# First layer: feed-forward chunks four slots ahead of the heads, weights unpacked by quarters, mask of the maxima on VectorE

**Profile.** The page is one execution under the profiler, slowest core; times in us unless marked ns, Lnnn a source line. Parts: engine busy times, 40 slices in busy tenths (PEclk is TensorE's granted clock), DMA queues, the critical chain, the costliest instruction groups (busy, mean ns, idle before and its releaser), DMA issues. The chain is left out here.

```text
span 393.1 us, 7419 instructions; the slowest of 8 cores (385.8 to 393.1 us)
## 1 busy us (share of the span) xinstructions
PE 339.8 (86%) x2831; PEld 220.8 (56%) x2831; DVE 314.6 (80%) x575; ACT 213.4 (54%) x368; POOL 190.9 (49%) x116
## 2 busy tenths in 40 slices
PE   5929799999899999989788998787868969989994
PEld 2413235555355545556356876565746858767883
DVE  5587865799989855987878789999999892978764
ACT  4632474586557566744466675554545852556321
POOL 6354474375538447541546454444345663667000
PEclk9985559989889999999999999998989999999999
DMA  7676640000001112110213221112222242242000
GB/s 193 208 214 187 173 148 2 2 3 2 1 3 36 73 40 70 55 57 2 82 61 108 82 82 56 55 53 85 85 84 86 90 156 85 90 159 96 2 0 27
DMA packets 15919, 30.36 MB, mean 77 GB/s; under 512 B 2137, under 2 KB 11227, under 8 KB 15884
## 3 DMA queue, kind: packets, MB, share of 16 engines
q1 hardware_dynamic: 15884, 29.89, 24.6%
HBM read 28.02 MB, written 1.84 MB: 76 GB/s over the span
## 5 line engine op out<-in xcount | busy, mean ns | idle before, releaser
L1243 POOL TENSOR_TENSOR a_pn<-a_ex,a_pn 128x768 f16<-128x768 f32 x16 | 26.3, 1642 | 60.3 <-DVE a_pn L1526 60.3
L86 PE MATMUL bank<-s_xT,b_wffn 128*128 128x512 f16 x192 | 51.6, 412 | 3.9 <-DVE b_g L984 3.9
L538 POOL TENSOR_TENSOR b_pT<-b_ex,b_pT 128x1280 f16<-128x1280 f32 x16 | 42.0, 2626 | 19.7 <-ACT b_pT L388 18.1
L1129 POOL TENSOR_TENSOR s_w<-s_stage_pieces,s_w 128x1600 f16<-128x1600 f32 (+2 forms) x13 | 39.6, 3046 | 15.7 <-ACT s_w L1120 15.1
L799 ACT ACTIVATE b_ex<-bank 128x512 f32<-128x512 f32 (+1 forms) x48 | 23.4, 523 | 31.1 <-PE bank L596 29.7
L86 PE MATMUL bank<-s_wv,s_xT 128*128 128x128 f16 x384 | 26.3, 230 | 14.6 <-DVE a_qq L1499 14.6
L376 POOL TENSOR_TENSOR b_hT<-b_gp,b_hT 128x512 f16<-128x512 f32 x15 | 20.9, 1394 | 35.1 <-ACT b_hT L805 35.1
L86 PE MATMUL bank<-s_xo,s_w 128*128 128x256 f16 x300 | 35.2, 273 | 0.0
L86 PEld LDWEIGHTS bank<-s_wv,s_xT 128*128 128x128 f16 x384 | 23.9, 103 | 16.0 <-DVE a_qq L1499 15.8
L887 DVE TENSOR_REDUCE b_nm<-bank 128x1 f32<-128x512 f32 (+1 forms) x64 | 27.4, 482 | 5.8 <-PE bank L570 5.8
L1426 ACT ACTIVATE a_ex<-bank,a_nbias 128x512 f32<-128x512 f32 (+1 forms) x32 | 18.5, 580 | 24.6 <-DVE a_nbias L1514 23.3
(11 more groups left out here) (228 smaller groups left out, 818.8 us busy)
## 6 DMA issues: line engine op xcount, KB each, us to landing
s_stage_pieces<-in_w SPq DMA_DIRECT2D x8, 800.0 KB, 4.3
fp_codes<-in_codes SPq DMA_DIRECT2D x6, 512.0 KB, 7.9
fp_scales<-in_scales SPq DMA_DIRECT2D x6, 512.0 KB, 8.9
s_stage_pieces<-in_w SPq DMA_DIRECT2D x4, 768.0 KB, 4.7
b_stage<-in_wqk SPq DMA_DIRECT2D x4, 512.0 KB, 3.3
s_stage_pieces<-in_wo SPq DMA_DIRECT2D x4, 512.0 KB, 3.8
s_stage_pieces<-in_wqk SPq DMA_DIRECT2D x4, 512.0 KB, 3.6
qk_stacks<-b_raw SPq DMA_DIRECT2D x12, 128.0 KB
```

The lines of the kernel that those rows point to most:

```text
L86: mm = pe.matmul(out, lhs[c][a], rhs[c][b], start=start and c == 0 and i == 0, stop=stop and c == n - 1 and i == 2, skip_group_check=True)
L538: pool.tensor_tensor(pT[:, h % 2, 1, :], ex[:, h % 2, :], pT[:, h % 2, 0, :], ALU.subtract).then_inc(p_lo, 1)
L1129: eng.tensor_tensor(lo, full, hi, ALU.subtract).then_inc(self.lo_done, 1)
L1243: pool.tensor_tensor(pn[:, n % 2, 1, :], ex[:, n % 2, :], pn[:, n % 2, 0, :], ALU.subtract).then_inc(pn_lo, 1)
```

**Old kernel.**

| what | value |
|---|---|
| time, median of 3 runs | 397.15 us (397.02 to 398.44) |
| the profiled execution's own time | 394.83 us |
| its span, slowest core | 393.1 us (cores 385.8 to 393.1) |
| PE busy | 339.8 us (86%) |
| VectorE busy | 314.6 us (80%) |
| ScalarE busy | 213.4 us (54%) |
| GpSimd busy | 190.9 us (49%) |
| mean granted TensorE clock, slowest core | 0.933 |

**Reference program.**

```python
# x: (4, 512, 256); two layers; this is what the first computes
xn = layernorm(x)
# attention: 16 heads of size 16, causal
q, k, v = xn @ Wq.T, xn @ Wk.T, xn @ Wv.T          # (b, h, t, 16)
attn = softmax(where(causal, q @ k.T / sqrt(16), -inf))
s = (attn @ v) @ Wo.T + bo
# feed-forward: weights are 4-bit codes with a scale for each block of 32
gate, up = xn @ Wg.T, xn @ Wu.T                     # 2048 columns
gelu = tanh(0.79788 * (gate + 0.044715 * gate**3)) * gate * 0.5 + gate * 0.5
g = silu((gelu * up) @ Wd.T)
x = x + s * g
# second layer: attention (16 heads of 128) and 16 experts, same form x + s * silu(...)
```

**Change tried.** The loop runs from slot -4 to slot 17, in which slot s has chunk s + 4 and head s - 1: five chunks come before head 0, and five heads after the last chunk's slot. The weights are unpacked in twelve units by quarters of 512 columns. Units 0 to 2 come before the loop, units 3 to 5 in slots -3 to -1 with the products by the scales on GpSimd, units 6 to 11 in slots 0, 1, 2, 4, 5 and 6 with the products on VectorE. All low parts of these weights are GpSimd's. The row scores lose their mask matmul; VectorE adds the mask and reduces in one instruction (`tensor_tensor_reduce`). The key scores keep theirs, after the three banks' score matmuls. The silu of the feed-forward's output is computed in slot 13 instead of after the loop, and the pieces of the second layer's weights are loaded from slot 10 on instead of 12.

```diff
-HALF0 = MLP // 2
+QUARTERS = 4
+QUART = MLP // QUARTERS
+QCHUNKS = NCH0 // QUARTERS
...
-        UNITS = [(m, half) for half in range(2) for m in range(3)]
+        UNITS = [(m, quart) for quart in range(QUARTERS) for m in range(3)]
...
-        PIECES_FROM = 12
+        PIECES_FROM = 10
...
-        def late_units(s):
-            return {0: [2], 4: [3], 6: [4], 8: [5]}.get(s, [])
-        FLAG = 2
+        UNIT_SLOT = {-3: 3, -2: 4, -1: 5, 0: 6, 1: 7, 2: 8, 4: 9, 5: 10, 6: 11}
+        POOL_UNITS = (3, 4, 5)
+        def unit_at(s):
+            return [UNIT_SLOT[s]] if s in UNIT_SLOT else []
+        def maxima_at(s):
+            return {-2: [0, 1], -1: [2, 3]}.get(s, [s + LEAD] if 0 <= s < H0 - LEAD else [])
         LEAD = 4
-        STEPS = NCH0 + FLAG + 1
+        FIRST, STEPS = -4, H0 + 2
+        SILU_SLOT = FIRST + NCH0 + 1
...
@@ SyncE: order of the loads
+                load_codes(0)
                 sp.dma_start(qst[:, :, 0:2 * D], w0[:, :, 0:2 * D]).then_inc(qk_loaded, 16)
-                sp.dma_start(qst[:, :, 2 * D:3 * D], w0[:, :, 2 * D:3 * D]).then_inc(vo_loaded, 16)
-                sp.dma_start(ost, A["wo0"].rearrange("(c p) n -> p c n", p=P)).then_inc(vo_loaded, 16)
-                load_codes(0)
+                sp.dma_start(qst[:, :, 2 * D:3 * D], w0[:, :, 2 * D:3 * D]).then_inc(v_loaded, 16)
                 load_codes(1)
+                load_codes(2)
+                sp.dma_start(ost, A["wo0"].rearrange("(c p) n -> p c n", p=P)).then_inc(other, 16)
...
@@ GpSimd: the loop
-                for s in range(STEPS):
+                for s in range(FIRST, STEPS):
                     h = s - 1
-                    f = s - FLAG
-                    if 0 <= f - 1 < NCH0 - 1:
+                    f = s - FIRST
+                    if 0 <= f - 1 < NCH0:
                         hidden_lo(pool, f - 1)
+                    for u in unit_at(s - 1):
+                        for nib in range(2):
+                            unit_lo(pool, u, nib)
                     if 0 <= h < H0:
                         pool.wait_ge(p_hi, h + 1)
                         pool.wait_ge(exp_done, 3 * h + 3)
                         pool.tensor_tensor(pT[:, h % 2, 1, :], ex[:, h % 2, :], pT[:, h % 2, 0, :],
                                            ALU.subtract).then_inc(p_lo, 1)
-                    for u in late_units(s - 1):
-                        unit_lo(pool, u, 0)
+                    for u in unit_at(s):
+                        if u in POOL_UNITS:
+                            pool_weights(u)
...
@@ TensorE: row scores, key scores
-                            pe.matmul(X[b][:, col:col + w], q[:, i * P:(i + 1) * P], k[:, 0:w], start=True, stop=False,
-                                      skip_group_check=True)
-                            mm = pe.matmul(X[b][:, col + i * P:col + w], ident_b[:, :], causal[:, :], start=False,
+                            mm = pe.matmul(X[b][:, col:col + w], q[:, i * P:(i + 1) * P], k[:, 0:w], start=True,
                                            stop=True, skip_group_check=True)
...
-                        for kb in BANKKEYS[b]:
+                        for n, kb in enumerate(BANKKEYS[b]):
...
-                                      qs[first:first + ROWS, row, kb * P:T], start=True, stop=False, skip_group_check=True)
+                                      qs[first:first + ROWS, row, kb * P:T], start=n == 0, stop=False,
+                                      skip_group_check=True)
+                    for b in range(3):
+                        for kb in BANKKEYS[b]:
+                            col = KEYPLACE[kb][1]
                             mm = pe.matmul(X[b][:, col:col + P], ident_b[:, :], causal_t[:, :], start=False, stop=True,
                                            skip_group_check=True)
...
@@ ScalarE: silu inside the loop
+                    if s == SILU_SLOT:
+                        for i in range(2):
+                            act.wait_ge(d_mm, NCH0)
+                            act.wait_ge(gp_r, NCH0)
+                            act.activation(et[:, i, :], FB[i][:, :], ACT.Tanh, scale=0.5).then_inc(e_t, 1)
...
@@ VectorE: maxima, units
-                            ins = dve.tensor_reduce(nm[:, g, par, m, i:i + 1], X[b][:, col:col + (i + 1) * P],
-                                                    axis=AX.X, op=ALU.max, negate=True)
+                            w = (i + 1) * P
+                            ins = dve.tensor_tensor_reduce(out=masked[:, b * T + col:b * T + col + w], in0=X[b][:, col:col + w],
+                                                           in1=causal[:, T - w:T], scale=-1.0, scalar=-MASKED,
+                                                           op0=ALU.add, op1=ALU.min,
+                                                           accum_out=nm[:, g, par, m, i:i + 1])
...
+                    for u in unit_at(s):
+                        if u not in POOL_UNITS:
+                            unit_bits(u)
+                            for nib in range(2):
+                                unit_weights(u, nib)
...
-                    for u in late_units(s):
-                        unit_bits(u)
-                        unit_weights(u, 0)
-                    for u in late_units(s - 1):
-                        unit_lo(dve, u, 1)
```

More of the change, by code:

```diff
@@ L300, in layer0 @@
         x_loaded = [sem(f"x_loaded{j}") for j in range(2)]
-        qk_loaded, vo_loaded, biases, other, made = (
-            sem(n) for n in ("qk_loaded", "vo_loaded", "biases_loaded", "other_loaded", "constants_made"))
-        fp4_loaded = [sem(f"fp4_loaded{u}") for u in range(6)]
+        qk_loaded, v_loaded, biases, other, made = (
+            sem(n) for n in ("qk_loaded", "v_loaded", "biases_loaded", "other_loaded", "constants_made"))
+        fp4_loaded = [sem(f"fp4_loaded{u}") for u in range(LOADS)]
         scaled = sem("scaled")
-        pack_done, bits, w_ready, w_hi, w_lo = (
-            sem("packed"), sem("bits"), sem("w_ready"), sem("w_hi"), [sem(f"w_lo{i}") for i in range(2)])
+        pack_done, bits, byte_ready, w_ready, w_hi, w_lo = (
+            sem("packed"), sem("bits"), sem("byte_ready"), sem("w_ready"), sem("w_hi"), [sem(f"w_lo{i}") for i in range(2)])
         qkvo_hi, qkvo_lo = sem("qkvo_hi"), sem("qkvo_lo")
@@ L343, in w_target @@
         def w_target(u, nib):
-            m, half = UNITS[u]
-            cols = slice(half * HALF0, (half + 1) * HALF0)
+            m, quart = UNITS[u]
+            cols = slice(quart * QUART, (quart + 1) * QUART)
             if m < 2:
@@ L462, in _ @@
                 stack(0)
-                load_codes(2)
+                for u in (3, 4, 5):
+                    load_codes(u)
                 stack(1)
+                for u in (6, 7, 8):
+                    load_codes(u)
                 maxima_in(0)
-                for u in range(3, len(UNITS)):
+                for u in (9, 10, 11):
                     load_codes(u)
@@ L515, in _ @@
                                        ALU.subtract).then_inc(qkvo_lo, 1)
+                for u in range(2):
+                    for nib in range(2):
+                        unit_lo(pool, u, nib)
+                pool.wait_ge(other, 48)
                 pool.wait_ge(qkvo_hi, 3)
@@ L518, in _, with pool_weights @@
                 for nib in range(2):
[L519 to L529, removed]
-                for s in range(STEPS):
+                    unit_lo(pool, 2, nib)
+                def pool_weights(u):
+                    m, quart = UNITS[u]
+                    pool.wait_ge(byte_ready, u + 1)
+                    pool.wait_ge(scaled, POOL_UNITS.index(u) + 1)
+                    pool.wait_ge(w_ready, 2 * u)
+                    pool.wait_ge(w_hi, 2 * u - 2)
+                    shaped = (lambda ap: ap) if m < 2 else (lambda ap: ap.rearrange("p (j d) -> p j d", d=D))
+                    for nib in range(2):
+                        pool.tensor_tensor(w_full(u, nib), shaped(fp4.byte[:, nib, :].bitcast(FP8)),
+                                           shaped(fp4.scales[m][:, quart * QUART:(quart + 1) * QUART]),
+                                           ALU.mult).then_inc(w_ready, 1)
+                for s in range(FIRST, STEPS):
                     h = s - 1
-                    f = s - FLAG
-                    if 0 <= f - 1 < NCH0 - 1:
+                    f = s - FIRST
+                    if 0 <= f - 1 < NCH0:
                         hidden_lo(pool, f - 1)
+                    for u in unit_at(s - 1):
+                        for nib in range(2):
+                            unit_lo(pool, u, nib)
                     if 0 <= h < H0:
@@ L668, in _ @@
                         mm.then_inc(v_mm, 1)
[L669 to L677, removed]
-                    h = s - 1
-                    f = s - FLAG
-                    late = h % 4 == 0 and f >= 0
+                for s in range(FIRST, STEPS):
+                    h = s - 1
+                    f = s - FIRST
```

(103 more changed lines are left out.)

116 lines of the change are left out of this document (54 added, 62 removed).

**Estimate beforehand.** No engine full; slots paced by handover between PE and other engines. Early slots to 52 us, shared to 135, heads and drain to 159, 17 us earlier; about 6 given back: 386 us, 11 less, range 376 to 397.

**Effect.** The changed kernel takes 412.97 us (median of 4 runs, 407.13 to 421.59) against 397.79 us before. The profiled execution took 409.8 us, its slowest core 408.1 us.

A forecast was written before the change was run, and what follows sets the result against it.

The forecast's parts named there:

- The lead: Five chunks placed before head 0, five heads after the last chunk; output's turn to end near 159 us, 17 us earlier.
- the sum: Slot times added: early chunks to 52 us, shared slots to 135, heads alone and drain to 159; kernel 386 us.
- the 6 us given back: Early chunks share their slots with unpacking and maxima, which costs about 6 us of the 17 us gain.
- Early chunks: Five slots before head 0, each a chunk alone of about 5.2 us, from near 26 us to near 52 us.
- The chain: A chunk alone: six matmuls of 412 ns and about four ScalarE and VectorE steps of some 0.68 us, about 5.2 us.
- Shared slots: 11 slots with a head and a chunk lose VectorE's low parts and mask matmuls: estimated 7.5 us each, ending near 135 us.
- Heads alone: Five heads after the last chunk, 2.63 us on GpSimd and some PE work: estimated 4 us each, plus 4 to drain.
- The other side that was named: Early slots at low clock, 8 us each, and 64 masked reductions at 0.7 us: about 408 us; slower had chance 0.14.

**Why the prediction was wrong.**

**The main cause.** The prediction charged the unpacking of the weights to the early chunks, about 6 us with their maxima, and gave the slots that hold a head and a chunk 7.5 us, less than before's mean of 7.8, with no term for the unpacking there. The changed kernel still unpacks nine quarter units inside its slots (a unit is a quarter of one of the three matrices, a slot one turn of the loop), and there that work lengthens the slot. With the unpacking of these nine units left out, the kernel took 384.1 us, 0.969 of before, where the changed kernel takes 1.031 of before: some 25 us. On the slowest core 5.5 us of it lie ahead of head 0 and 20.2 us in the 11 slots that hold a head and a chunk. Half of the 20.2 us is in two slots that ran at granted clocks of 0.64 and 0.63 with the unpacking and at 1.00 without it. The lead that was to pay for itself does not: with the unpacking out of the way, five chunks ahead of the first head took 384.1 us and one chunk 380.5 us. No run separates VectorE's, ScalarE's and GpSimd's share of the unpacking, nor the quarters from the move of the low parts to GpSimd.

**Where the sum missed.** The sum put head 0 at 52 us, the end of the shared slots at 135, and the end of the output's turn (the last PE step of the heads) at 159 us, or 165 with the 6 us given back. Measured were 63.4, 156.8 and 190.9 us: 11.4 us too late at head 0, 10.4 more in the shared slots, 10.1 more at the end. With the unpacking left out the turn ended at 165.4 us and the kernel took 384.1 us, where 165 and 386 us were forecast. That nearness is luck: head 0 then came 5.9 us later than in the sum, the shared slots took 9.8 us less and the end 10.3 us more.

**Early chunks: 5.2 us each, head 0 at 52 us.** Head 0 came at 63.4 us. The chain itself was sized well: with no unpacking in the loop the five chunks began 4.6 to 6.0 us apart after one another, and head 0 at 57.9 us. The three units in those slots put head 0 5.5 us later, and the first chunk's square began at 29.3 us instead of the chain at 26.

**Shared slots: 11 at 7.5 us, 83 us, because VectorE loses the low parts and PE the mask matmuls.** This is the step whose mechanism failed, and it measured 93.4 us; without the unpacking it measured 73.2 us. The slots without a unit did shrink, to 6.1 us where before's took 7.6 (with the mask back on PE they took 7.0). Four slots with a unit's VectorE steps took 8.2 to 9.5 us at a clock of 1.00, and the two in which a group's maxima are turned (the row maxima of four heads, transposed for the key scores) 14.05 and 13.81 us at the low clock, where without the unpacking they took 8.7 at 1.00. VectorE did lose the low parts, 9.3 us of its time in the first layer before, but smaller units cost more in all. These are VectorE's groups that take the bits apart, multiply by the scales and subtract the low parts, from 10 to 192 us, of the kernel before and then of the kernel after.

```profile
L877 DVE SCALAR_TENSOR_TENSOR fp_codes<-fp_byte,fp_scales 128x1024 f32<-128x1024 fp8e3 x5 | 6.1, 1223 | 0.1
L877 DVE SCALAR_TENSOR_TENSOR fp_high_w<-fp_byte,fp_scales 128x1024 f32<-128x1024 fp8e3 x5 | 6.1, 1218 | 0.0
L865 DVE TENSOR_TENSOR fp_byte<-fp_mag,fp_sign 128x1024 uint16<-128x1024 uint16 x6 | 6.0, 992 | 0.2
...
L364 DVE TENSOR_TENSOR b_wffn<-fp_high_w,b_wffn 128x1024 f16<-128x1024 f32 x2 | 5.3, 2673 | 0.0
...
L364 DVE TENSOR_TENSOR b_wdown<-fp_high_w,b_wdown 128x1024 f16<-128x1024 f32 x2 | 4.0, 1990 | 1.8 <-issue 1.8
...
L861 DVE TENSOR_SCALAR fp_sign<-fp_packed 128x512 uint16<-128x512 uint16 x6 | 3.6, 603 | 0.0
L860 DVE TENSOR_SCALAR fp_mag<-fp_packed 128x512 uint16<-128x512 uint16 x6 | 3.6, 592 | 3.6 <-ACT fp_packed L745 3.6
...
L863 DVE TENSOR_SCALAR fp_sign<-fp_packed 128x512 uint16<-128x512 uint16 x6 | 2.6, 441 | 0.0
...
L862 DVE TENSOR_SCALAR fp_mag<-fp_packed 128x512 uint16<-128x512 uint16 x6 | 1.7, 283 | 0.0
```

```profile
L905 DVE SCALAR_TENSOR_TENSOR fp_high_w<-fp_byte,fp_scales 128x512 f32<-128x512 fp8e3 x9 | 8.1, 897 | 0.0
L889 DVE TENSOR_SCALAR fp_sign<-fp_packed 128x256 uint16<-128x256 uint16 x12 | 7.5, 622 | 0.0
L905 DVE SCALAR_TENSOR_TENSOR fp_codes<-fp_byte,fp_scales 128x512 f32<-128x512 fp8e3 x9 | 7.1, 790 | 0.3
L888 DVE TENSOR_SCALAR fp_mag<-fp_packed 128x256 uint16<-128x256 uint16 x12 | 6.9, 576 | 4.3 <-ACT fp_packed L772 3.6 <-issue 0.7
...
L893 DVE TENSOR_TENSOR fp_byte<-fp_mag,fp_sign 128x512 uint16<-128x512 uint16 x12 | 5.9, 495 | 0.4
...
L890 DVE TENSOR_SCALAR fp_mag<-fp_packed 128x256 uint16<-128x256 uint16 x12 | 3.6, 297 | 0.0
...
L891 DVE TENSOR_SCALAR fp_sign<-fp_packed 128x256 uint16<-128x256 uint16 x12 | 2.6, 216 | 0.0
```

Taking the bits of the same weights apart cost 17.5 us of VectorE in halves and 26.5 us in quarters. Half as many columns do not make a step half as long: alone it takes 210 ns instead of 280, and two of the steps have means of 576 and 622 ns, with the waits beside GpSimd in them. These 9.0 us use up the low parts' gain. The products rose from 12.2 to 15.2 us, though three units' products went to GpSimd, so VectorE's unpacking took 41.7 us where it had taken 39.0. GpSimd, which got them, is also what VectorE's steps wait for.

**What before did with the same work.** Busy time by stretch of three slots of the kernel before: one with a unit's bits and products, one with the end of a unit's unpacking and one without.

```profile
92.64:100.25 7.61, 7.61 (x61) 4.12 (x60) 7.51 (x13) 6.59 (x10) 3.71 (x2) 1.00 0.01 2
120.50:128.10 7.60, 7.60 (x62) 4.11 (x61) 7.53 (x12) 4.82 (x8) 6.72 (x4) 1.00 0.19 64
128.10:135.70 7.60, 7.60 (x62) 4.11 (x61) 5.89 (x11) 4.26 (x7) 3.78 (x2) 1.00 0.21 77
```

All take 7.60 us. VectorE has 5.89 us to do in the last and some 7.5 in the others, so this part of the unpacking filled idle time. Two slots of before with a part of a unit's unpacking took much longer, and both ran at a low clock:

```profile
50.06:60.49 10.43, 10.43 (x49) 3.91 (x49) 6.04 (x11) 6.13 (x9) 8.29 (x3) 0.51 0.30 104
100.25:114.16 13.91, 12.03 (x68) 5.36 (x68) 12.89 (x22) 5.15 (x9) 6.65 (x4) 0.75 0.00 1
```

In the first PE was busy throughout, so its 10.4 us do not price the unit. The second is one in which a group's maxima are turned, and the first such slot took 9.2 us at 1.00. So before, too, can pay for unpacking with the clock. It unpacks four of its six halves in its loop, the changed kernel nine of its twelve quarters. No run left out before's unpacking, so how much of the 25 us before pays too stays open, and with it how much of the 14.9 us against before is the unpacking's.

**Heads alone: an estimated 4 us each, 24 us to the end.** They took 34.1 us to the turn's end, and 34.3 without the unpacking in the loop. The step took a head's price from GpSimd's 2.63 us and some PE work. The timeline of the kernel after shows the missing parts:

```profile
175.21 3.52 POOL L564 TENSOR_TENSOR b_pT<-b_ex,b_pT 128x1280 f16<-128x1280 f32 x1 [3.29 <-DVE b_pT L395]
176.19 3.23 DVE L395 CAST b_pT<-b_ex 128x1280 f16<-128x1280 f32 x1
178.79 0.71 PE L643 MATMUL bank<-b_vs,b_pT 128*128 128x33 f16 x20 [3.78 <-POOL b_pT L564]
```

PE waits 3.78 us for GpSimd's low part; that waited 3.29 us for VectorE's cast, and the next head's cast took 3.23 us beside it (0.81 us alone). Five heads without their chunks took only 6.2 us less than before's end, not the 16 that the sum needed. They ran at a mean granted clock of 0.61, before's end at 1.00; what that costs here no run separates.

**The lead's balance.** Without the unpacking, five chunks ahead put head 0 9.3 us later than one chunk (57.9 us, and 48.6 us on core 6 of the run with one chunk, whose span is within 0.1 us of the slowest), and gave back 2.3 us in the shared slots (73.2 and 75.5) and 4.4 us at the end, up to the turn (33.3 and 37.7). A chunk alone (4.6 to 6.0 us) and a head alone (5.7 us on the average of the first four) each take about as long as a slot that holds both (6.1 us).

**The other side that was named**, the low clock in the early slots and dearer masked reductions at 408 us, had the sum nearly right for other reasons. The masked reductions cost 484 ns against 482, with 82 ns for reading each accumulator (5.2 us in all), and the mask back on PE won nothing (1.040 of before).

```profile
L916 DVE DVE_READ_ACCUMULATOR2_ANT b_nm<- 128x1 f32 x64 | 5.2, 82 | 0.0
```

The early slots took 6.8 us each, not 8, at a granted clock of 0.80. The low clock showed its loss in the shared slots instead.

**What fell besides.** ScalarE's and GpSimd's order of the unpacking (409.9 us with it changed) and the key scores' order (412.4 us) are not the cause. The changed kernel is also built with `dynamic_dma_scratch_size=1024`, which before's is not. No run takes that back, but the runs without the unpacking, which beat before, have it too.

**What to carry to other kernels.**

Before work is moved into a slot, look at the busy time of every engine in that slot: in slots that PE paced at 7.6 us, VectorE's unpacking cost nothing while it had idle time; in the changed kernel, whose slots take 6.1 us without it, such work lengthened them. Read the granted clock of a slot before pricing what is in it: half of the loss in the shared slots lay in two slots at the low clock, one of which held none of VectorE's unpacking. Splitting a unit finer pays only if its small steps stay short beside their neighbours; price them by the mean of the trace, with GpSimd running, and not by their columns. Pulling two interleaved streams apart gains nothing if either stream alone takes a slot about as long as both.

**What was not expected of the hardware.**

A VectorE step on 16-bit data of 128x256 takes 0.21 us alone and up to 2.64 us when it starts while GpSimd works (1.19 us beside an instruction of 1.16 us). It then ends with GpSimd's instruction (106.44 + 2.64 = 109.08 us against 106.40 + 2.60 = 109.00 us). The page "SBUF — State Buffer" of the Trainium skill, section "SBUF: two separate sides", says that the port pair shared by VectorE and GpSimd is an exclusive lock held for a whole instruction, not a split of bandwidth, and that only some VectorE instructions need it; the trace agrees, with these 2.64 us, and with the chunk's step of line 1020, which has one input in PSUM and in the changed kernel took 0.68 us both beside GpSimd (from 117.52 us) and on the average.

The stretch with heads alone ran at a mean granted clock of 0.61, and 20 us of it at 0.50, that is at the lower of the clock's two levels (1.2 GHz), with PE busy 6.9 of the 10 us ahead of it (themselves at 0.69) and 4.6 of 10 us in it. Before, with chunks in these slots, the stretch had 1.00.
